# A quantising stage's scaling, dealt to three engines in a single-core image block

## Chip, core and metric

The kernel runs on one core of a Trainium2 chip. The metric is the device time of one execution in microseconds (us). The core has TensorE (PE in the profile), VectorE (DVE), ScalarE (ACT), GpSimd (POOL) and SyncE (SP), each with its own instruction queue; they wait for one another through semaphores.

## What is computed

One block works on an image `x` of 256 channels and 96 x 96 pixels (9,216 tokens). A normalised copy goes through a filter in the frequency domain, whose result gates a 1x1 convolution; then each token goes to one of eight experts. The part that matters here is the filter's quantising:

```python
x = jax.lax.stop_gradient(x_chw)
C, H, W = x.shape
a = jnp.abs(x)
mn = a.min(axis=(1, 2), keepdims=True)
ptp = a.max(axis=(1, 2), keepdims=True) - mn
q = jnp.floor(255.0 * (a - mn) / ptp)
f = jnp.fft.fftshift(jnp.fft.fft2(q), axes=(-2, -1))
...
m = m.at[crow - dr:crow + dr, ccol - dc:ccol + dc].set(1.0)
out = jnp.abs(jnp.fft.ifft2(jnp.fft.ifftshift(f * m, axes=(-2, -1))))
```

So each channel's magnitudes are scaled to 0 to 255 and rounded down; of the transform only the few lowest frequencies are needed, which the kernel gets by products with a small table.

## The kernel before

All stages run over 18 chunks of 512 tokens (`NCH`, `CHUNK`). A chunk in channel layout is a tile of 128 partitions x 2 halves of the channels (`KC`) x 512 tokens; `work_uc[0]` to `work_uc[3]` are four such buffers. `fc` holds the whole normalised image in this layout.

1. **First stage** (until about 84 us): `x` is loaded, turned to tokens, normalised (ScalarE L567 and GpSimd L468 take two of four tiles each), turned back (`turn_f`) and kept in `fc`; VectorE takes each channel's greatest and least magnitude. GpSimd also issues the "blank" writes here: `blank_slots(q)` (L474) writes one of eight slices of the table `slot_rows` in memory with a constant row. Slices 0 to 2 are issued in the last rounds of the stage, slices 3 to 7 right behind it.
2. **Range steps**: seven tiny VectorE instructions (L810 to L821) make each channel's scale, offset and bias in `qs`; each raises the semaphore `range_steps`.
3. **Quantising stage** (about 87 to 123 us), the one that changes. For chunk k: ScalarE's `magnitude` (L587) writes |fc| to `work_uc[k % 2]`; ScalarE's `scale_half` (L596) scales channel half 0 and VectorE's `scale_f` (L829) channel half 1, both into `work_uc[2 + k % 2]`; TensorE's `turn_q` transposes the chunk (eight transposes, L1203) into PSUM; VectorE's `levels` (L836) rounds it to bf16 in `qT`; TensorE's `sums` (L1245) multiplies with the table. On ScalarE the order is `magnitude` k, `scale_half` k-1; on VectorE `scale_f` k, `levels` k-1; on TensorE `turn_q` k, `sums` k-1. GpSimd has nothing to do in this stage.
4. **Wave stage** (128 to about 210 us): products (L1268), squares (ScalarE L604, L605), a sum on GpSimd (L491), a root (ScalarE L610), a split on VectorE (L884, L886) and the query product. GpSimd also issues six blank writes to `token_y` here (L496).
5. Gating, routing and scatter, then the experts from about 375 us, then the sum and the store.

Each queue is written out in order by hand: `unrolled` writes every round out, `pipeline` keeps a hardware loop of two chunks after a first few rounds. `hold` is a wait that, inside such a loop, is followed by an increment of a dummy semaphore (lines L68 and L70 in the profile):

```python
def hold(eng, semaphore, n, held):
    eng.wait_ge(semaphore, n)
    if not isinstance(n, int):
        eng.sem_inc(held, 1)
```

`past(k, n)` says whether chunk k has one n before it. `magnitude` of chunk k waits until the scalings of chunk k-2 are done, since it overwrites what they read; the scalings of chunk k wait until `turn_q` of chunk k-2 is done (`q_turned`).

Of the kernel before, what the change touches and what calls it, by code (L numbers as in the profile page):

```python
# [25 lines left out]
ALU = mybir.AluOpType  # L26
ACT = mybir.ActivationFunctionType
# [4 lines left out]
P = 128  # L32
# [3 lines left out]
CHUNK = CT * P  # L36
NCH = HW // CHUNK
# [11 lines left out]
ROWS = 12288  # L49
BLANK = 12  # L50
# [15 lines left out]
# [7 lines that stand above are left out]
def past(k, n):  # L73

    return not isinstance(k, int) or k >= n
# [26 lines left out]
def unrolled(n, turn, stages):  # L102

    for s in range(n + max(lag for lag, _ in stages)):
        for lag, stage in stages:
            k = s - lag
            if 0 <= k < n:
                stage(k, k % turn, lambda d, k=k: k // d)


def program(nc, x, wT, b_qv, gate_w, gate_b, w1, w2, b12T, fwd, inv, out):
    ctx = ExitStack()
    with ctx:
        def sem(name):
            return ctx.enter_context(nc.semaphore(name))

        def sb(name, shape, dt, where=ctx):
            return where.enter_context(nc.sbuf_tensor(name, shape, dt))
# [63 lines left out]
        qs = sb("qs", [P, 7, KC], F32, one)  # L182
# [59 lines left out]
        held = sem("held")  # L242
# [8 lines left out]
        range_steps = sem("range_steps")  # L251
        magnitudes = sem("magnitudes")
        scaled = sem("scaled")
        scaled_0 = sem("scaled_0")
        q_turned = sem("q_turned")
        qT_ready = sem("qT_ready")
        dft_done = sem("dft_done")
# [71 lines left out]
        work_uc = [t[:, :].rearrange("p (u n) -> p u n", u=KC) for t in work]  # L329
# [94 lines left out]
        def _(pool):  # L424
# [48 lines left out]
            def blank_slots(q):  # L473
                pool.dma_start(slot_rows.rearrange("(p r) c -> p r c", p=P)[:, q * BLANK:(q + 1) * BLANK, :],  # L474
                               blank[:, :, :].broadcast_to([P, BLANK, ROW])).then_inc(blanks, 16)
# [5 lines left out]
                    blank_slots(k - (NCH - 3))  # L481

            unrolled(NCH, 2, [(1, x_offset), (1, x_part), (1, blank_rows)])
            for q in range(3, ROWS // P // BLANK):
                blank_slots(q)

            def power(k, m, over):
                hold(pool, squared, k * 2 + 2, held)
# [48 lines left out]
        def _(act):  # L537
# [45 lines left out]
            def magnitude(k, m, over):  # L583
                if past(k, 2):
                    hold(act, scaled, k - 1, held)
                    hold(act, scaled_0, k - 1, held)
                act.activation(work_uc[m][:, :, :], fc[:, :, bass.ds(k * CHUNK, CHUNK)], ACT.Abs  # L587
                               ).then_inc(magnitudes, 1)

            def scale_half(k, m, over):  # L590
                hold(act, magnitudes, k + 1, held)
                if isinstance(k, int) and k == 0:
                    act.wait_ge(range_steps, 7)
                if past(k, 2):
                    hold(act, q_turned, k - 1, held)
                act.activation(work_uc[2 + m][:, 0, :], work_uc[m][:, 0, :], ACT.Identity, bias=qs[:, 6, 0:1],  # L596
                               scale=qs[:, 4, 0:1]).then_inc(scaled_0, 1)

            pipeline(act, NCH, 2, [(0, magnitude), (1, scale_half)])


# [140 lines left out]
        def _(dve):  # L742
# [82 lines left out]
            def scale_f(k, m, over):  # L825
                dve.wait_ge(magnitudes, k + 1)
                if past(k, 2):
                    dve.wait_ge(q_turned, k - 1)
                dve.tensor_scalar(work_uc[2 + m][:, 1, :], work_uc[m][:, 1, :], qs[:, 5, 1:2], qs[:, 4, 1:2],  # L829
                                  ALU.subtract, ALU.mult).then_inc(scaled, 1)  # L830

            def levels(k, m, over):
                dve.wait_ge(q_turned, k + 1)
                if past(k, 2):
                    dve.wait_ge(dft_done, k - 1)
                dve.tensor_scalar(qT[m][:, :, :], tokens_of(2 * m), ROUND, ROUND, ALU.add, ALU.subtract  # L836
                                  ).then_inc(qT_ready, 1)

            pipeline(dve, NCH, 2, [(0, scale_f), (1, levels)])


# [354 lines left out]
        def _(pe):  # L1196
            pe.wait_ge(made, MADE)

            def to_tokens(bank, src, count=P):

                for j in range(CT):
                    for u in range(KC):
                        last = pe.transpose(tokens_of(bank)[:, j, u * P:(u + 1) * P], src[:, u, j * P:(j + 1) * P],  # L1203
                                            ident[:, :])
                return last
# [28 lines left out]
            def turn_q(k, m, over):  # L1234
                pe.wait_ge(scaled, k + 1)
                pe.wait_ge(scaled_0, k + 1)
                if past(k, 2):
                    pe.wait_ge(qT_ready, k - 1)
                to_tokens(2 * m, work_uc[2 + m]).then_inc(q_turned, 1)

            def sums(k, m, over):
# [7 lines left out]
                last.then_inc(dft_done, 1)  # L1249

            pipeline(pe, NCH, 2, [(0, turn_q), (1, sums)])

            pe.wait_ge(coef_steps, 12)
# [270 lines left out]
```

## Time and profile before

| | |
|---|---|
| median of 3 runs | 956.56 us (955.69 to 956.76) |
| profiled execution, its time | 956.91 us |
| profiled execution, its span | 955.1 us |
| mean granted clock of TensorE | 0.928 of full speed |
| TensorE / VectorE / ScalarE / GpSimd busy | 89% / 73% / 64% / 29% |

The profile is of one execution. The span runs from the first to the last recorded instruction; the execution's own time is 1.8 us longer. Times in the rows are microseconds from the span's start unless marked ns. The letter q behind an engine (ACTq) is its instruction queue. "issue" in the chain is time in which the engine waited for nothing that the profile shows.

### The profile page before, as it was taken

The numbers are of one execution on the slowest core, as the hardware profiler recorded it, in microseconds if no ns is written. First come the engines' busy times: TensorE is split into PE (matmuls) and PEld (weight loads), VectorE is DVE, ScalarE is ACT, GpSimd is POOL, SyncE is SP. The second block draws the span as 40 slices with busy tenths as digits, with TensorE's granted clock in tenths as the row PEclk, the third lists the DMA queues.
The fourth block names the chain that finished last, engine by engine and source line by source line (L and its number), as shares of the span: only waits on it lengthen the run. The fifth ranks groups of instructions, "written<-read, shape, count | busy, mean of one in ns | idle before, by whom it ended". The sixth has DMA issues, their size and how long they took to land.

```text
span 955.1 us, 15111 instructions
## 1 busy us (share of the span) xinstructions
PE 845.8 (89%) x4958; PEld 562.9 (59%) x4958; DVE 696.1 (73%) x1577; ACT 607.1 (64%) x926; POOL 275.6 (29%) x294
## 2 busy tenths in 40 slices
PE   5655769999999987999999999999999999999375
PEld 4544638888888975555555555555555555554154
DVE  5997858988888872577777877777778777755553
ACT  5887846643444551687786776877867768766133
POOL 3335037540656553011112222111222221111300
PEclk9885969999999966999999999999999999999665
DMA  6459965500332115223123042231231421000299
GB/s 189 133 171 222 237 161 201 184 5 12 113 112 77 62 45 143 76 72 94 22 87 100 11 136 69 69 103 22 87 108 32 134 72 43 6 1 21 65 384 343
DMA packets 58533, 100.90 MB, mean 106 GB/s; under 512 B 6422, under 2 KB 37194, under 8 KB 58344
## 3 DMA queue, kind: packets, MB, share of 16 engines
q1 hardware_dynamic: 38936, 50.91, 17.9%
q0 software_dynamic: 13664, 38.93, 14.2%
q10 hardware_dynamic: 5872, 10.29, 2.8%
q8 instruction: 33, 0.54, 0.2%
q14 instruction: 28, 0.23, 0.1%
HBM read 51.76 MB, written 53.47 MB: 110 GB/s over the span
## 4 chain that ended last, share of the span: by engine, by line
PE 71%; DMA 6%; DVE 6%; issue 4%; ACT 3%; POOL 2%; ACTq 0%; DVEq 0%; POOLq 0%; SPq 0%
PE banks L1376 24%; PE banks L1393 24%; PE banks L1337 5%; PE banks L1276 3%; DMA out_dram<-planar 3%; PE banks L1406 2%; PE banks L1360 2%; PE banks L1329 2%; PE banks L1203 2%; PE banks L1211 2%; DVE hi L884 2%; DMA slot_rows<-ut,slot 2%; POOL slot_rows L506 1%; PE banks L1268 1%; ACT ut L567 1%
## 5 line engine op out<-in xcount | busy, mean ns | idle before, releaser
L1376 PE MATMUL banks<-x_hl,w_hl 128*128 128x480 f16 x1152 | 264.7, 366 | 0.0
L1393 PE MATMUL banks<-h_hl,w_hl 128*128 128x480 f16 x1152 | 264.2, 366 | 0.5 <-DVE y L1126 0.5
L517 POOL DMA_INDIRECT token_y<-y_rows,number x96 | 107.1, 1116 | 424.2 <-DVE y_rows L1144 402.4
L1117 DVE TENSOR_TENSOR h_hl<-h,h_hl 128x480 f16<-128x480 f32 x192 | 125.7, 655 | 132.8 <-ACT h L671 128.5
L670 ACT ACTIVATE h_hl<-banks,b_here,units 128x480 f16<-128x480 f32 x192 | 144.2, 751 | 122.2 <-PE banks L1376 120.0
L1393 PEld LDWEIGHTS banks<-h_hl,w_hl 128*128 128x128 f16 x1152 | 112.6, 98 | 121.4 <-issue 1.5
L1376 PEld LDWEIGHTS banks<-x_hl,w_hl 128*128 128x128 f16 x1152 | 112.9, 98 | 105.6 <-issue 0.4
L671 ACT ACTIVATE h<-banks,b_here,units 128x480 f32<-128x480 f32 x192 | 142.9, 744 | 0.0
L506 POOL DMA_INDIRECT slot_rows<-ut,slot x72 | 79.5, 1104 | 82.9 <-DVE slot L1007 66.4
L1337 PE MATMUL banks<-wv,fc 128*128 128x256 f32 x288 | 75.9, 393 | 0.0
L1203 PE MATMUL banks<-ident,work 128*128 128x128 f32 x288 | 46.5, 315 | 20.9 <-DMA work<-in_x 8.0
L491 POOL TENSOR_TENSOR work<-work,ut 128x1024 f32<-128x1024 f32 x18 | 43.1, 2395 | 70.0 <-ACT ut L605 46.2
L567 ACT ACTIVATE ut<-xt,shift,rstd 128x256 f32<-128x256 f32 x72 | 37.4, 590 | 35.8 <-DMA slot_rows<-ut,slot 30.4
L1276 PE MATMUL banks<-wq_hl,hi 128*128 128x256 f32 x288 | 58.5, 295 | 1.7 <-DVE lo L886 1.6
L745 DVE BATCH_NORM_STATS2 bn<-xt 128x6 f32<-128x256 f32 (+1 forms) x144 | 54.5, 414 | 0.3
L1211 PE MATMUL banks<-ident,total 128*128 128x128 f32 x144 | 30.3, 383 | 27.1 <-DVE total L1189 22.3
L1337 PEld LDWEIGHTS banks<-wv,fc 128*128 128x128 f32 x288 | 50.6, 195 | 5.2
L1203 PEld LDWEIGHTS banks<-ident,work 128*128 128x128 f32 x288 | 39.0, 164 | 23.8 <-issue 20.8
L1211 PE MATMUL banks<-ident,work 128*128 128x128 f32 x144 | 24.5, 325 | 28.3 <-ACT work L567 23.7
L1276 PEld LDWEIGHTS banks<-wq_hl,hi 128*128 128x128 f32 x288 | 46.0, 193 | 5.6 <-issue 2.0
L691 ACT ACTIVATE y_rows<-banks,prob 120x256 f32<-120x256 f32 x96 | 40.3, 471 | 12.4 <-PE banks L1406 7.9
L1068 DVE SCALAR_TENSOR_TENSOR w_hl<-w_raw,units,w_hl 128x512 f16<-128x512 f32 x64 | 45.5, 744 | 0.0
(157 smaller groups left out, 1378.4 us busy)
## 6 DMA issues: line engine op xcount, KB each, us to landing
w_raw<-in_w SPq DMA_DIRECT2D x16, 1024.0 KB, 6.0
slot_rows<-ut POOLq DMA_DIRECT2D x8, 1590.0 KB, 25.9
rows<-slot_rows SPq DMA_DIRECT2D x24, 496.9 KB, 6.9
work<-in_x SPq DMA_DIRECT2D x18, 512.0 KB, 3.7
token_y<-ut POOLq DMA_DIRECT2D x6, 1536.0 KB, 7.1
y_in<-token_y SPq DMA_DIRECT2D x18, 512.0 KB, 12.4
out_dram<-planar ACTq DMA_DIRECT2D x18, 512.0 KB, 6.2
ut<-in_inv SPq DMA_DIRECT2D x18, 96.0 KB, 2.0
```

The source lines that it names most:

```text
L506: pool.indirect_dma_start(out=slot_rows[:, :], out_offset=bass.IndirectOffsetOnAxis(slot[m % 3][:, j:j + 1], 0), in_=ut[:, m % 3 * CT + j, ...
L517: pool.indirect_dma_start(out=token_y[:, :], out_offset=bass.IndirectOffsetOnAxis(number[m % PAIR][:, j:j + 1], 0), in_=y_rows[m % 2][:, j ...
L670: act.activation(h_hl[f % 4][:, 0, :], part, ACT.Relu, bias=bias, scale=unit)
L671: act.activation(h32[f % 2][:, :], part, ACT.Relu, bias=bias, scale=unit).then_inc(h_ready, 1)
L745: dve.bn_stats(bn6[:, j, :], xt[:, bass.ds(k * CT + j, 1), :].rearrange("p j c -> p (j c)")).then_inc(done, 1)
L1117: dve.tensor_tensor(part[:, 1, :], h32[f % 2][:, :], part[:, 0, :], ALU.subtract).then_inc(h_lo, 1)
L1203: last = pe.transpose(tokens_of(bank)[:, j, u * P:(u + 1) * P], src[:, u, j * P:(j + 1) * P], ident[:, :])
L1211: last = pe.transpose(banks[:, bank + u, j * P:(j + 1) * P], src(j)[:, u * P:(u + 1) * P], ident[:, :])
L1276: pe.matmul(out_tile, a[:, u, :], w[:, b, u, :], start=n == 0, stop=False)
L1337: pe.matmul(o, fc[:, u, bass.ds(k * CHUNK + j * P, P)], wv[:, u, :], start=u == 0, stop=False)
L1376: last = pe.matmul(o, w1_hl[b][:, wp, u, f * P:(f + 1) * P], x_hl[m % 2][:, xp, u, :], start=n == 0, stop=n == 5)
L1393: last = pe.matmul(banks[:, 3 + u, 0:STEP], w2_hl[b][:, wp, f, u * P:(u + 1) * P], part[:, hp, :], start=f == 0 and wp + hp == 0, stop=f = ...
```

## The change

The scaling of a chunk is dealt out anew. GpSimd's new `scale_first` scales channel half 0 (all 512 tokens), ScalarE's `scale_half` now scales tokens 0 to 255 of channel half 1, and VectorE's `scale_f` tokens 256 to 511 of channel half 1. GpSimd's part has its own semaphore `scaled_1`, for which `turn_q` and `magnitude` wait besides the two that they waited for. The five blank writes that GpSimd issued ahead of the stage, one behind the other, are now issued one behind its part of every second chunk (0, 2, 4, 6, 8).

```diff
--- before.py
+++ after.py
@@ -252,6 +252,7 @@
         magnitudes = sem("magnitudes")
         scaled = sem("scaled")
         scaled_0 = sem("scaled_0")
+        scaled_1 = sem("scaled_1")
         q_turned = sem("q_turned")
         qT_ready = sem("qT_ready")
         dft_done = sem("dft_done")
@@ -481,8 +482,21 @@
                     blank_slots(k - (NCH - 3))
 
             unrolled(NCH, 2, [(1, x_offset), (1, x_part), (1, blank_rows)])
-            for q in range(3, ROWS // P // BLANK):
-                blank_slots(q)
+
+            def scale_first(k, m, over):
+                pool.wait_ge(magnitudes, k + 1)
+                if k == 0:
+                    pool.wait_ge(range_steps, 6)
+                if k >= 2:
+                    pool.wait_ge(q_turned, k - 1)
+                pool.tensor_scalar(work_uc[2 + m][:, 0, :], work_uc[m][:, 0, :], qs[:, 5, 0:1], qs[:, 4, 0:1],
+                                   ALU.subtract, ALU.mult).then_inc(scaled_1, 1)
+
+            def blank_more(k, m, over):
+                if k % 2 == 0 and 3 + k // 2 < ROWS // P // BLANK:
+                    blank_slots(3 + k // 2)
+
+            unrolled(NCH, 2, [(0, scale_first), (0, blank_more)])
 
             def power(k, m, over):
                 hold(pool, squared, k * 2 + 2, held)
@@ -584,6 +598,7 @@
                 if past(k, 2):
                     hold(act, scaled, k - 1, held)
                     hold(act, scaled_0, k - 1, held)
+                    hold(act, scaled_1, k - 1, held)
                 act.activation(work_uc[m][:, :, :], fc[:, :, bass.ds(k * CHUNK, CHUNK)], ACT.Abs
                                ).then_inc(magnitudes, 1)
 
@@ -593,8 +608,8 @@
                     act.wait_ge(range_steps, 7)
                 if past(k, 2):
                     hold(act, q_turned, k - 1, held)
-                act.activation(work_uc[2 + m][:, 0, :], work_uc[m][:, 0, :], ACT.Identity, bias=qs[:, 6, 0:1],
-                               scale=qs[:, 4, 0:1]).then_inc(scaled_0, 1)
+                act.activation(work_uc[2 + m][:, 1, 0:CHUNK // 2], work_uc[m][:, 1, 0:CHUNK // 2], ACT.Identity,
+                               bias=qs[:, 6, 1:2], scale=qs[:, 4, 1:2]).then_inc(scaled_0, 1)
 
             pipeline(act, NCH, 2, [(0, magnitude), (1, scale_half)])
 
@@ -826,8 +841,8 @@
                 dve.wait_ge(magnitudes, k + 1)
                 if past(k, 2):
                     dve.wait_ge(q_turned, k - 1)
-                dve.tensor_scalar(work_uc[2 + m][:, 1, :], work_uc[m][:, 1, :], qs[:, 5, 1:2], qs[:, 4, 1:2],
-                                  ALU.subtract, ALU.mult).then_inc(scaled, 1)
+                dve.tensor_scalar(work_uc[2 + m][:, 1, CHUNK // 2:], work_uc[m][:, 1, CHUNK // 2:], qs[:, 5, 1:2],
+                                  qs[:, 4, 1:2], ALU.subtract, ALU.mult).then_inc(scaled, 1)
 
             def levels(k, m, over):
                 dve.wait_ge(q_turned, k + 1)
@@ -1234,6 +1249,7 @@
             def turn_q(k, m, over):
                 pe.wait_ge(scaled, k + 1)
                 pe.wait_ge(scaled_0, k + 1)
+                pe.wait_ge(scaled_1, k + 1)
                 if past(k, 2):
                     pe.wait_ge(qT_ready, k - 1)
                 to_tokens(2 * m, work_uc[2 + m]).then_inc(q_turned, 1)
```

## Rows read from the trace of the kernel before

**Rows 1.** The page's first part: busy time, share of the span, instructions of each engine.
```profile
PE 845.8 (89%) x4958; PEld 562.9 (59%) x4958; DVE 696.1 (73%) x1577; ACT 607.1 (64%) x926; POOL 275.6 (29%) x294
```

**Rows 2.** The chain of waits, 113 to 117 us: start, duration, what.
```profile
114.82 0.80 ACT work L596
115.62 0.23 issue
```

**Rows 3.** Timeline, 115.5 to 119 us: start, duration, engine, line, operation, idle before.
```profile
115.81 1.06 ACT L587 ACTIVATE work<-fc 128x1024 f32 x1 [0.20 <-ACT work L596]
...
115.85 1.09 PE L1203 MATMUL banks<-ident,work 128*128 128x128 f32 x8 [0.78 <-ACT work L596]
...
116.77 0.43 PE L1245 MATMUL banks<-basis_f,qT 128*128 x8
116.77 0.80 ACT L596 ACTIVATE work<-work,qs 128x512 f32<-128x512 f32 x1
116.97 1.22 DVE L836 TENSOR_SCALAR qT<-banks 128x1024 bf16<-128x1024 f32 x1 [0.35 <-PE banks L1203]
...
117.67 1.06 PE L1203 MATMUL banks<-ident,work 128*128 128x128 f32 x8 [0.47 <-issue]
117.77 1.06 ACT L587 ACTIVATE work<-fc 128x1024 f32 x1 [0.20 <-ACT work L596]
```

**Rows 4.** Timeline, 96.9 to 99 us, VectorE's and ScalarE's instructions.
```profile
96.95 0.54 DVE L829 TENSOR_SCALAR work<-work,qs 128x512 f32<-128x512 f32 x1
...
97.41 1.22 DVE L836 TENSOR_SCALAR qT<-banks 128x1024 bf16<-128x1024 f32 x1
...
98.15 1.06 ACT L587 ACTIVATE work<-fc 128x1024 f32 x1 [0.20 <-ACT work L596]
98.54 0.54 DVE L829 TENSOR_SCALAR work<-work,qs 128x512 f32<-128x512 f32 x1
```

**Rows 5.** Groups by line and shape, 20 to 130 us: busy us, mean ns, idle before.
```profile
L468 POOL TENSOR_SCALAR work<-xt,rstd,shift 128x256 f32<-128x256 f32 x32 | 17.6, 560 | 1.7
...
L567 ACT ACTIVATE work<-xt,shift,rstd 128x256 f32 x28 | 15.3, 592 | 2.6 <-POOL shift L461 2.4 <-issue 0.2
...
L596 ACT ACTIVATE work<-work,qs 128x512 f32<-128x512 f32 x18 | 14.3, 799 | 1.8 <-DVE qs L821 1.8
...
L456 POOL TENSOR_SCALAR below<-mv 128x4 f32<-128x4 f32 x15 | 3.3, 222 | 18.3 <-DVE mv L751 18.2
...
L844 DVE CAST wq_hl<-ut 128x512 fp32r<-128x512 f32 x1 | 0.4, 418 | 0.0
```

**Rows 6.** Queue instructions of `hold`'s two lines: ns min/median/max, first and last start.
```profile
L68 ACTq EVENT_SEMAPHORE  x348: 17/38/1647, 18.2 to 890.6; - x174
...
L70 ACTq EVENT_SEMAPHORE  x213: 17/17/17, 19.8 to 951.8; - x107
```

**Rows 7.** Timeline, GpSimd and VectorE in the wave stage.
```profile
143.01 2.38 POOL L491 TENSOR_TENSOR work<-work,ut 128x1024 f32<-128x1024 f32 x1 [1.23 <-DVE lo L886]
...
145.03 0.91 DVE L884 CAST hi<-work 128x1024 fp32r<-128x1024 f32 x1
...
145.33 1.24 POOL L496 DMA_DIRECT2D token_y<-ut  x1
...
209.35 0.68 DVE L884 CAST hi<-work 128x1024 fp32r<-128x1024 f32 x1
```

**Rows 8.** Timeline, 70 to 101 us, the start of the quantising stage.
```profile
80.12 6.14 POOL L474 DMA_DIRECT2D slot_rows<-ut  x6
...
87.11 1.00 DVE L829 TENSOR_SCALAR work<-work,qs 128x512 f32<-128x512 f32 x2
...
88.25 3.79 PE L1203 MATMUL banks<-ident,work 128*128 128x128 f32 x16 [5.67 <-DVE work L829]
```

**Rows 9.** Stretches of 10 us: busy of each engine, PEclk, DMA share, GB/s.
```profile
84.00:94.00 10.00, 5.75 (x32) 5.43 (x33) 7.29 (x15) 7.63 (x9) 2.27 (x3) 0.50 1.02 234
...
114.00:124.00 10.00, 7.08 (x88) 6.15 (x86) 8.84 (x12) 5.84 (x7) 0.00 (x0) 1.00 1.02 232
124.00:134.00 10.00, 4.47 (x13) 1.24 (x14) 2.77 (x15) 3.17 (x4) 2.27 (x1) 0.54 0.49 115
```

## The prediction, made before the changed kernel was run

> **What bounds the kernel now.** I read the page first: TensorE is busy for 89% of the span and VectorE for 73%, GpSimd for 29% [rows 1]. These are averages over very different stages, so I went to the stage that the change touches. It runs from about 87 us (first scaling) to about 123 us (last `levels`): 18 chunks, each with `magnitude` and a half of the scaling on ScalarE, the other half of the scaling and `levels` on VectorE, then `turn_q` and `sums` on TensorE.
>
> The chain of waits says what sets the pace: from chunk to chunk it goes from TensorE's transposes back to ScalarE's L596 and a short gap [rows 2]. The timeline of one chunk shows why. `magnitude` starts at 115.81, the scaling at 116.77, the next `magnitude` at 117.77 [rows 3]: ScalarE's period is 1.96 us, and it is a closed loop inside ScalarE. The scaling starts 0.96 after `magnitude`, takes 0.80, and then `magnitude` waits 0.20 for the semaphores, of which its own engine's `scaled_0` comes last (it asks for chunk k-2, and that scaling ended only just before). The others have air: VectorE ran at 1.59 us a chunk when it was itself the last (two scalings at 96.95 and 98.54 with `levels` at 97.41 between [rows 4]), and TensorE needs 1.09 + 0.43 us at full clock [rows 3]. So what is taken from ScalarE here comes off the end, until another engine binds; everything behind the stage is started by it.
>
> **What the change takes from ScalarE.** L596 goes from 512 to 256 elements. The same engine, function and operands (ACTIVATE with a scale and a bias from SBUF) at 256 are in L567, 592 ns, against 799 ns at 512 [rows 5]: minus 0.207 us for each chunk.
>
> **What it adds to ScalarE.** A third `hold` ahead of `magnitude`, on `scaled_1`. It stands behind the `scaled_0` that is released last, so it is paid in full, each time: a wait of 38 ns as its median row shows and an increment of 17 ns [rows 6], 0.055 us. Bounds: 0.034 (both at 17 ns) and 0.09 (if one of the 35 ns register operations is needed too). New period if ScalarE still binds: 0.96 + 0.592 + 0.20 + 0.055 = 1.81 us, against 1.96: 0.15 us per chunk, in a range of 0.12 to 0.17.
>
> **VectorE.** L829 goes from 512 to 256 elements. Its slope is taken from the copy-like operations that run in its place with GpSimd quiet: 0.42 us for 512 elements (L844) and 0.68 for 1024 (the last L884): 0.52 ns per element [rows 5, 7], so 0.54 - 0.13 = 0.41 us. Its own cycle falls from 1.59 to 1.46 us. It is not on the path, so this is worth nothing by itself, but it leaves 1.81 - 1.46 = 0.35 us of slack.
>
> **GpSimd.** It gets 128x512 per chunk. Its `tensor_scalar` with two scalars from SBUF takes 560 ns for 256 elements, and 222 ns for 4 [rows 5]: 1.34 ns per element, so 0.90 us for 512. Upper bound 1.12 (two of 256), lower bound 0.56 (no more than one of 256). Beside it, after each even chunk from 0 to 8, one blank write is issued: six of them in a row took 6.14 us, 1.02 each [rows 8]. Two chunks cost 2 x 0.90 + 1.02 and some waits, about 3.1 us, under the 3.62 that two chunks take. GpSimd does not bind by load.
>
> **The lock between VectorE and GpSimd.** This is what speaks against the change. In the wave stage L884, which takes 0.68 us alone, starts at 145.03 while GpSimd's L491 runs (143.01 + 2.38 = 145.39), and ends at 145.94: 0.55 after GpSimd's end [rows 7]. So it stood until GpSimd was through. L829 is of the same kind, one input, SBUF to SBUF. It will stand still when it meets GpSimd's scaling, by up to 0.90 us. L836 (`levels`) reads PSUM and takes 1.22 us for 1024 elements [rows 3], about twice as long as L884 for as many; I take it as free of this.
>
> Does it meet it? Let A be the start of `magnitude` k+1. A semaphore reaches the next engine about 0.10 us after the end (the turn at 117.67 after the scaling that ends at 117.57 [rows 3]), so GpSimd starts at A + 1.06 + 0.10 = A + 1.16. The turn of k-1 starts 0.10 to 0.23 after ScalarE's scaling [rows 2, 3], which ended 0.255 before A, and `levels` k-1 starts 1.12 after the turn (116.97 after 115.85 [rows 3]): about A + 1.03. VectorE comes to its scaling k+1 1.13 later (98.54 after 97.41 [rows 4]), at A + 2.16 to A + 2.2; GpSimd is through at A + 1.16 + 0.90 = A + 2.06, 0.1 to 0.15 us before. After a blank write GpSimd is 0.1 to 0.3 late, and the two touch for as long: inside VectorE's 0.35 us of slack. With 1.12 us for GpSimd they touch by 0.1 in each chunk, inside it too. So I price the lock at nothing in the steady part.
>
> The issue of a blank write beside VectorE's scaling: L496 was issued at 145.33 in the middle of that L884, took 1.24 us as each of its six did, and L884 ended as it does without it [rows 7]. Nothing is added. The Trainium skill says otherwise ("SBUF — State Buffer", the box on "DVE blocks DMA"): GpSimd can't write descriptors while VectorE runs an operation on two ports. The trace shows no such wait in L496. By the rule each of the five issues would be up to 0.4 us longer, VectorE's next scaling would stand as much longer, and the gain would be some 0.5 us smaller.
>
> **The start of the stage** is where it costs. VectorE starts its first two scalings at 87.11 [rows 8], and GpSimd is released by the range step just ahead of them (`range_steps` at 6), within 0.1 us of the same time. If GpSimd is first, VectorE's part of chunk 0 ends at 88.0 + 0.27 and the first turn starts at 88.4; if VectorE's two are first, GpSimd ends at 88.75 and the turn starts at 88.95; it was 88.25. Then GpSimd issues the first blank write (1.02 us [rows 8], or 1.24 as L496's) ahead of its part of chunk 1, which is ready at 90.1 to 91.0; `magnitude` 3 waits for that, and starts at 90.2 to 91.1. TensorE runs at half clock (1.2 GHz) until about 94 us (0.50 in the row of 84 to 94 [rows 9]), and its turns of 1.9 us (3.79 for two [rows 8]) keep chunks 2 to 4 where they were or 0.15 to 0.7 later. Turn 1 starts at 90.3 to 91.1, turn 2 about 2.2 later (1.9 and the rest of `sums`), over at 94.4 to 95.1; `levels` 2 starts with its end and VectorE's scaling 4 is over 1.13 + 0.41 later, at 96.0 to 96.6; `magnitude` 6 waits for that, and `magnitude` 7 comes 1.81 later, at 97.9 to 98.5 us, against 98.15 before [rows 4]: a gain of 0.3 to a loss of 0.3.
>
> **The blank writes.** Eight are issued, the last at about 86 before (the six from 80.12 take 6.14 us [rows 8]), now at about 104. The DMA engines are full from 84 to 124 and about half of the next 10 us [rows 9]: what was issued by 86 kept them at work for over 40 us. Three blanks are out by 81, at some 7 us each; the fourth comes at 88 to 89, when about one and a half are left, and from then on GpSimd issues one in 3.6 us. The transfers don't run dry and end where they ended; who waits for them stands behind the wave stage. Nothing.
>
> **The sum.** From `magnitude` 7 to 17: 10 x 0.15 = 1.5. The start: 0.3 gained to 0.3 lost, taken as 0. The last turn but one follows ScalarE's own scaling, which is shorter by 0.2: 0.2. Together 1.7 us (1.2 to 2.3 with the bounds). The stage behind starts that much earlier and is the same. The profiled execution has a span of 955.1 and a time of 956.91, so 953.4 and 955.2; the median of the runs is 0.35 below that execution, so 954.9 there.
>
> **Rivals.**
> A. Main case: ScalarE still binds at 1.81 us. 954.3 to 955.4. Chance 0.55. For it: a closed loop inside one engine.
> B. More than that: the added hold is hidden, and ScalarE's whole 0.207 x 18 = 3.7 us comes through but for what the start and the unhidden rest take (0.2 to 1.4): 956.56 - 3.5 to 956.56 - 2.3, 953.1 to 954.3. For it: the waits are issued while others run; against: this one stands behind the last release. Chance 0.20.
> C. The change does nothing in sum: what ScalarE gives, the start (0.7 late, the clock rising as much later) and the touches after blank writes take back. 955.5 to 957.5. Chance 0.12.
> D. The other side: GpSimd and VectorE fall into step. If GpSimd starts more than 0.24 us after `levels`, it is still at work when VectorE comes to its scaling, which then stands, ends late, and makes the next `levels` late. At worst VectorE's cycle is 1.46 + 0.90 = 2.36 us, 0.40 over today's: 16 x 0.40 = 6.4 us slower, 963; it decides as soon as the stand is over 0.5 us a chunk (1.46 + 0.50 = 1.96). 958.5 to 963. For it: the margin is 0.15 us. Against: the same turn that lets `levels` go lets GpSimd go. Chance 0.13.
> The Trainium skill states the lock of D as a rule ("SBUF — State Buffer", who interferes with whom): whichever of the two starts first keeps the shared ports for its whole instruction. The trace agrees, with the 0.55 us above.
>
> **How the numbers follow.** A difference under 0.2% (1.9 us, 954.65 to 958.5) can't be told from none. Of A a third lies under 954.65, two thirds above; with B that is 0.38 faster; two thirds of A and C give 0.49 same; D is 0.13 slower. The range leaves out the low end of B and D: 953.3 to 957.8. A's own range is 954.3 to 955.4.
>
> **What would show it.** In the profile after: L596's successor at 0.59 us, `magnitude` to `magnitude` at 1.81 us between 98 and 116 us (not 1.76, 1.96 or more); GpSimd's scaling at 0.90 us; VectorE's scaling at 0.41 us in most chunks and up to 1.3 in the first two; the chain of waits still over ScalarE; the first blank ahead of GpSimd's part of chunk 1; the wave stage's first product some 1.7 us earlier than before. I am wrong if VectorE's scaling lasts 0.9 us or more in the steady part, if GpSimd's takes over 1.3, or if the clock, in this stage or in the next, rises later by more than the work before it moved.

## The result: slower by 0.9%, and the profile after

The changed kernel took 965.04 us (median of 4 runs, 964.21 to 965.61) against 956.29 us for the kernel before on the same chip: a ratio of 1.0092, 95% interval 1.0077 to 1.0106. That is 8.75 us slower, outside the predicted range and on the other side of the forecast of 1.7 us gained.

The groups of the quantising stage in the profile after (line, engine, operation, shapes, count, busy us, mean ns, idle before) answer to [rows 5]. L492 is GpSimd's new part, L844 VectorE's, L611 ScalarE's, L602 `magnitude`, L475 the blank writes, L1218 `turn_q`, whose idle time is split by what ended it:

```profile
L492 POOL TENSOR_SCALAR work<-work,qs 128x512 f32<-128x512 f32 x18 | 37.3, 2081 | 6.5 <-DVE qs L836 6.0 <-PE banks L1218 0.3
...
L602 ACT ACTIVATE work<-fc 128x1024 f32 x14 | 14.9, 1061 | 11.9 <-POOL work L492 11.9
L844 DVE TENSOR_SCALAR work<-work,qs 128x256 f32<-128x256 f32 x18 | 11.9, 668 | 0.0
L611 ACT ACTIVATE work<-work,qs 128x256 f32<-128x256 f32 x18 | 10.4, 585 | 1.8 <-DVE qs L836 1.8
...
L475 POOL DMA_DIRECT2D slot_rows<-ut x5 | 5.4, 1083 | 0.0
```

```profile
L1218 PE MATMUL banks<-ident,work 128*128 128x128 f32 x144 | 24.8, 329 | 19.8 <-POOL work L492 15.5 <-DVE work L844 3.6 <-ACT work L611 0.7
```

ScalarE's part takes 0.585 us, as forecast (0.59). GpSimd's takes 2.08 us, where the prediction had 0.90 and an upper bound of 1.12. The timeline of three chunks behind the last blank write answers to [rows 3]:

```profile
115.64 14.41 POOL L492 TENSOR_SCALAR work<-work,qs 128x512 f32<-128x512 f32 x7 [0.28 <-PE banks L1218]
...
119.97 1.07 ACT L602 ACTIVATE work<-fc 128x1024 f32 x1 [0.50 <-POOL work L492]
...
120.05 1.09 PE L1218 MATMUL banks<-ident,work 128*128 128x128 f32 x8 [0.62 <-POOL work L492]
...
122.03 1.07 ACT L602 ACTIVATE work<-fc 128x1024 f32 x1 [0.51 <-POOL work L492]
...
122.32 0.41 DVE L844 TENSOR_SCALAR work<-work,qs 128x256 f32<-128x256 f32 x1
...
124.08 1.06 ACT L602 ACTIVATE work<-fc 128x1024 f32 x1 [0.50 <-POOL work L492]
```

GpSimd runs seven scalings without a break, 2.06 us each, and every `magnitude` waits 0.50 for it, where it waited 0.20 for ScalarE itself [rows 3]. The chain of waits there is GpSimd from chunk to chunk and no longer ScalarE [rows 2]:

```profile
119.75 1.44 POOL work L492
121.20 0.61 issue
121.81 1.39 POOL work L492
```

While blank writes are issued the period of two chunks is 5.2 us: two scalings of 2.07 and one issue of 1.08. And the start of the stage, beside [rows 8]:

```profile
86.93 1.10 DVE L844 TENSOR_SCALAR work<-work,qs 128x256 f32<-128x256 f32 x2
87.01 2.21 POOL L492 TENSOR_SCALAR work<-work,qs 128x512 f32<-128x512 f32 x1 [6.00 <-DVE qs L836]
...
89.18 1.09 POOL L475 DMA_DIRECT2D slot_rows<-ut  x1
89.34 1.06 ACT L602 ACTIVATE work<-fc 128x1024 f32<-128x1024 f32 x1 [1.63 <-POOL work L492]
...
89.37 1.94 PE L1218 MATMUL banks<-ident,work 128*128 128x128 f32 x8 [6.97 <-POOL work L492]
```

The first turn starts at 89.37, not at 88.25; the second, behind a blank write and another scaling, at 92.54. TensorE's granted clock fell back to 1.2 GHz for a part of the stage, 0.84 in the mean of both stretches from 94 to 114 (busy time of PE, PEld, DVE, ACT and POOL, then the granted clock, as in [rows 9]); before, with a turn every 1.96 us and not every 2.6, it was at 2.4 GHz throughout.

```profile
94.00:104.00 10.00, 6.51 (x64) 6.07 (x63) 7.66 (x8) 5.69 (x9) 9.90 (x7) 0.84 1.03 237
104.00:114.00 10.00, 6.37 (x64) 5.96 (x63) 8.05 (x8) 5.74 (x9) 9.90 (x7) 0.84 1.02 234
```

GpSimd was at work for 9.90 of each 10 us there, so the slower turns cost the stage little: GpSimd's only wait for a turn in the whole stage is the 0.28 us in the row at 115.64. The wave stage begins at 137.16 us, 9.38 us later than before (127.78). The profiled execution took 964.21 us, 7.3 more than the one before: some 2 us come back between the gating stage (9.1 us late) and the experts (6.9 us late), which I could not attribute.

The sum of the stage's loss: the first turn starts 1.1 us later; five issues of 1.08 in GpSimd's queue are 5.4; and the 17 chunks behind the first take 2.06 us each in place of 1.92 (before, the first turn started at 88.25 and the last at 120.96), 2.3. That is 8.8 of the 9.4; the wait of 0.28 is part of the rest.

### The profile page after: what moved, and what is told of

Read it like the earlier page. It is cut to its first block, busy times and chain, and to the rows that moved or that the text cites. A ratio compares the mean times of both kernels' runs of the same rounds, so it can differ in the third digit from the quotient of the medians.

```text
span 961.7 us, 15169 instructions
## 1 busy us (share of the span) xinstructions
PE 845.3 (88%) x4958; PEld 564.0 (59%) x4958; DVE 698.6 (73%) x1577; ACT 603.1 (63%) x926; POOL 312.2 (32%) x312
## 4 chain that ended last, share of the span: by engine, by line
PE 67%; DVE 6%; DMA 5%; issue 5%; POOL 4%; ACT 3%; ACTq 0%; DVEq 0%; POOLq 0%; SPq 0%
PE banks L1392 24%; PE banks L1409 24%; PE banks L1353 4%; PE banks L1292 3%; DMA out_dram<-planar 3%; POOL work L492 3%; PE banks L1422 2%; PE banks L1376 2%; PE banks L1226 2%; DVE hi L899 2%; PE banks L1345 2%; DMA slot_rows<-ut,slot 2%; POOL slot_rows L520 1%; ACT ut L581 1%; ACT planar L746 1%
## 5 line engine op out<-in xcount | busy, mean ns | idle before, releaser
L1218 PE MATMUL banks<-ident,work 128*128 128x128 f32 x288 | 50.5, 334 | 27.8 <-POOL work L492 15.5
L1218 PEld LDWEIGHTS banks<-ident,work 128*128 128x128 f32 x288 | 42.3, 175 | 30.7 <-issue 23.0
L1226 PE MATMUL banks<-ident,work 128*128 128x128 f32 x144 | 24.0, 320 | 27.4 <-ACT work L581 23.0
```

Of the source, the lines that this page charges most:

```text
L1226: last = pe.transpose(banks[:, bank + u, j * P:(j + 1) * P], src(j)[:, u * P:(u + 1) * P], ident[:, :])
```

## Experiments

The runs below are from three chips; each kernel is compared with runs of the kernel before on its own chip. Where an expectation speaks of a call, it means the runs on one of these chips. In the cuts of code, `...` stands for what is left out, and the waits and increments between the added instructions are left out too.

**First chip: form, length or company?** Why does GpSimd take 2.08 us for 512 elements, if L468 takes 0.56 for 256 [rows 5]? L468 multiplies and adds; the new part subtracts and multiplies. The probe puts 22 more instructions into the kernel before, where GpSimd is idle: three times each of the first seven below and once the last. `to` and `src` are tiles that the stage doesn't use; `four`, `five` and `six` are the columns of `qs` with the scale, the offset and the bias of channel half 0:

```diff
+pool.tensor_scalar(to[:, 0:512], src[:, 0:512], five, four, ALU.subtract, ALU.mult)
+pool.tensor_scalar(to[:, 0:512], src[:, 0:512], four, six, ALU.mult, ALU.add)
+pool.tensor_scalar(to[:, 0:256], src[:, 0:256], five, four, ALU.subtract, ALU.mult)
+pool.tensor_scalar(to[:, 0:256], src[:, 0:256], four, six, ALU.mult, ALU.add)
+pool.tensor_scalar(to[:, 0:512], src[:, 0:512], 0.5, 2.0, ALU.subtract, ALU.mult)
+pool.tensor_scalar(to[:, 0:512], src[:, 0:512], six, four, ALU.add, ALU.mult)
+pool.tensor_scalar(to[:, 0:512], src[:, 0:512], 0.5, None, ALU.mult)
...
+pool.tensor_scalar(to[:, :], src[:, :], four, six, ALU.mult, ALU.add)
```

> The kernel before, with 22 extra scalings on GpSimd into a free buffer beside the quantising stage, where GpSimd was idle: subtract then multiply, multiply then add, and add then multiply, on 512 and 256 elements, with scalars from SBUF and as constants. By the theory of the form (GpSimd is slow where the operations are subtract and multiply, and L468 was fast since it multiplies and adds): subtract-multiply takes 2.06 us at 512 and about 1.1 at 256, multiply-add 0.56 at 256 and 0.9 to 1.1 at 512. By the theory of the length (an instruction over 256 elements falls to a slower rate): both forms take 2.06 at 512 and 0.56 at 256. By the theory of the company (the neighbours' locks or the descriptor writes make it slow): nothing depends on form or length, and the durations scatter between 0.9 and 2.2.

Its rows in the same order (ns min/median/max, first and last start):

```profile
L495 POOL TENSOR_SCALAR ut<-xt,qs x3: 2084/2226/2609, 87.3 to 107.5; 128x512 f32<-128x512 f32 x3
...
L497 POOL TENSOR_SCALAR ut<-xt,qs x3: 769/769/771, 90.0 to 109.7; 128x512 f32<-128x512 f32 x3
...
L499 POOL TENSOR_SCALAR ut<-xt,qs x3: 1272/1398/1461, 90.9 to 110.6; 128x256 f32<-128x256 f32 x3
...
L501 POOL TENSOR_SCALAR ut<-xt,qs x3: 556/556/557, 92.3 to 112.1; 128x256 f32<-128x256 f32 x3
...
L503 POOL TENSOR_SCALAR ut<-xt x3: 1926/1967/1987, 92.9 to 112.7; 128x512 f32<-128x512 f32 x3
...
L505 POOL TENSOR_SCALAR ut<-xt,qs x3: 765/814/815, 94.9 to 114.8; 128x512 f32<-128x512 f32 x3
...
L507 POOL TENSOR_SCALAR ut<-xt x3: 1498/1557/1602, 95.8 to 115.7; 128x512 f32<-128x512 f32 x3
...
L510 POOL TENSOR_SCALAR ut<-xt,qs x1: 1196/1196/1196, 117.3 to 117.3; 128x1024 f32<-128x1024 f32 x1
```

The form decides. Multiply-add takes 0.556, 0.769 and 1.196 us for 256, 512 and 1024 elements, 0.83 ns per element; subtract-multiply takes 2.1 to 2.6 for 512 elements where multiply-add takes 0.77, beside the same neighbours and a few microseconds apart. The length is not it (256 elements are slow too, 1.27 to 1.46), nor the company.

**Multiply-add in the changed kernel:**

```diff
-pool.wait_ge(range_steps, 6)
+pool.wait_ge(range_steps, 7)
-pool.tensor_scalar(..., qs[:, 5, 0:1], qs[:, 4, 0:1], ALU.subtract, ALU.mult).then_inc(scaled_1, 1)
+pool.tensor_scalar(..., qs[:, 4, 0:1], qs[:, 6, 0:1], ALU.mult, ALU.add).then_inc(scaled_1, 1)
```

> The changed kernel with GpSimd's part as multiply then add (scale and bias, as ScalarE has them) in place of subtract then multiply, released one range step later. By the theory of the form: GpSimd's scaling falls to 0.9 to 1.1 us, GpSimd stops binding, the chunk's period is 1.8 us as ScalarE's loop allows, and the time is 954 to 956 us. By the theories of length or company: 2.06 us as before, and 965.

Measured: 954.37 us against 956.17, ratio 0.9984 (0.9975 to 0.9994). One pair of operations (with the one range step, of some 0.2 us, that it waits for besides) is worth about 1.1% of the kernel: 1.0092 against 0.9984. Its groups, and four lines of its timeline:

```profile
L492 POOL TENSOR_SCALAR work<-work,qs 128x512 f32<-128x512 f32 x18 | 14.0, 780 | 18.2 <-ACT work L602 11.3 <-DVE qs L836 6.2 <-PE banks L1218 0.4
...
L844 DVE TENSOR_SCALAR work<-work,qs 128x256 f32<-128x256 f32 x18 | 9.1, 509 | 0.0
```

```profile
94.57 1.07 POOL L475 DMA_DIRECT2D slot_rows<-ut  x1
94.83 0.89 DVE L844 TENSOR_SCALAR work<-work,qs 128x256 f32<-128x256 f32 x1
...
108.55 0.77 POOL L492 TENSOR_SCALAR work<-work,qs 128x512 f32<-128x512 f32 x1 [1.12 <-ACT work L602]
...
109.16 1.06 ACT L602 ACTIVATE work<-fc 128x1024 f32 x1 [0.28 <-ACT work L611]
109.55 0.41 DVE L844 TENSOR_SCALAR work<-work,qs 128x256 f32<-128x256 f32 x1
...
110.99 1.06 ACT L602 ACTIVATE work<-fc 128x1024 f32 x1 [0.28 <-ACT work L611]
```

This is the kernel that the prediction described: period 1.83 us (109.16 to 110.99), `magnitude` waiting 0.28 for ScalarE itself, and VectorE's scaling at 0.41 us where it comes after GpSimd's. But the row at 94.83 is new: VectorE's scaling takes 0.89 beside the issue of a blank write that began before it, and ends 0.08 us behind that issue (95.72 after 95.64).

**The same work in two pieces of 256**, operations as in the change:

```diff
+for n in range(2):
+    part = slice(n * (CHUNK // 2), (n + 1) * (CHUNK // 2))
+    last = pool.tensor_scalar(work_uc[2 + m][:, 0, part], work_uc[m][:, 0, part], ..., ALU.subtract, ALU.mult)
```

> The changed kernel with GpSimd's 512 elements in two instructions of 256, same operations. By the theory of the length: two of 0.56, about 1.1 us in all, and the time is 954 to 957 us. By the theory of the form: two of about 1.1 us, 2.1 to 2.3 in all, and 965 to 969 us.

Measured: 972.39 us, ratio 1.0167 (1.0150 to 1.0184); the pieces take 1.24 us each, 2.5 in all. The length is ruled out a second time, and the time is worse than expected, since the second piece adds 0.4 us.

**The blank writes back ahead of the stage**, nothing else changed back:

```diff
+for q in range(3, ROWS // P // BLANK):
+    blank_slots(q)
-unrolled(NCH, 2, [(0, scale_first), (0, blank_more)])
+unrolled(NCH, 2, [(0, scale_first)])
```

> The changed kernel with the five blank writes issued ahead of the stage again, as in the kernel before. If GpSimd binds and the blanks stand in its queue, the five issues of 1.08 us come off the stage: 5 x 1.08 less the 0.2 us by which ScalarE's or VectorE's turn then comes, 4.5 to 5.4 us earlier, so 959.5 to 960.5 us. If the blanks fell into time that GpSimd had anyway, 965.

Measured: 960.78 us, ratio 1.0050 (1.0033 to 1.0068), so 4.0 us (0.0042 x 956, by the intervals about 2 to 6) of the 8.8 are the blank writes in GpSimd's queue, where 4.5 to 5.4 were expected; the wave stage begins at 131.6 us, 5.5 earlier than in the changed kernel. GpSimd's scaling is as long as before (2.08 us): the issues of the blank writes beside it don't make it slow. And TensorE's granted clock was 1.00 in all stretches from 94 to 124 us here, so the 0.5% that are left are not the clock's in this stage.

**A second chip** (kernel before: 962.44). More forms first, the same way as before, twice each of the first seven and once the last:

```diff
+pool.tensor_scalar(to[:, 0:512], src[:, 0:512], four, four, ALU.mult, ALU.mult)
+pool.tensor_scalar(to[:, 0:512], src[:, 0:512], four, five, ALU.mult, ALU.subtract)
+pool.tensor_scalar(to[:, 0:512], src[:, 0:512], five, six, ALU.subtract, ALU.add)
+pool.tensor_scalar(to[:, 0:512], src[:, 0:512], five, six, ALU.add, ALU.add)
+pool.tensor_scalar(to[:, 0:512], src[:, 0:512], four, None, ALU.mult)
+pool.tensor_scalar(to[:, 0:512], src[:, 0:512], 0.5, 2.0, ALU.mult, ALU.add)
+pool.tensor_scalar(to[:, 0:512], src[:, 0:512], 0.0, 1.0, ALU.max, ALU.min)
...
+pool.tensor_scalar(to[:, :], src[:, :], five, four, ALU.subtract, ALU.mult)
```

> The kernel before with 15 extra scalings on GpSimd, as in the first probe, in other forms on 512 elements: multiply-multiply, multiply-subtract, subtract-add, add-add, one multiply alone, multiply-add with constants, max-min; and subtract-multiply once on 1024. If only what holds a subtract is slow: the multiply alone, multiply-multiply, add-add and max-min take about 0.8 us, and what holds a subtract 2.1. But the first probe had a multiply alone at 1.56, so the other theory is that a few pairs (multiply-add, add-multiply) are quick and all else is slow: then all here but multiply-add take 1.5 us or more. The 1024 take about 3.7 by the slope of 256 to 512.

```profile
L495 POOL TENSOR_SCALAR ut<-xt,qs x2: 764/1023/1282, 86.8 to 99.5; 128x512 f32<-128x512 f32 x2
...
L497 POOL TENSOR_SCALAR ut<-xt,qs x2: 2092/2166/2239, 88.2 to 100.3; 128x512 f32<-128x512 f32 x2
...
L501 POOL TENSOR_SCALAR ut<-xt,qs x2: 2077/2077/2077, 92.6 to 105.1; 128x512 f32<-128x512 f32 x2
...
L503 POOL TENSOR_SCALAR ut<-xt,qs x2: 1652/1736/1819, 94.8 to 107.3; 128x512 f32<-128x512 f32 x2
...
L505 POOL TENSOR_SCALAR ut<-xt x2: 619/641/663, 96.7 to 109.0; 128x512 f32<-128x512 f32 x2
...
L507 POOL TENSOR_SCALAR ut<-xt x2: 1924/1930/1935, 97.4 to 109.7; 128x512 f32<-128x512 f32 x2
...
L510 POOL TENSOR_SCALAR ut<-xt,qs x1: 3947/3947/3947, 111.7 to 111.7; 128x1024 f32<-128x1024 f32 x1
```

Multiply-multiply is quick too (0.76; its first, at the stage's start, 1.28 beside VectorE's). Add-add and max-min are slow though they hold no subtract, as is one multiply alone (1.5 to 1.8 in both probes). So neither expectation is right: the quick ones here are multiply-add, add-multiply and multiply-multiply, all others that I tried are slow. Subtract-multiply of 1024 takes 3.95, against 2.08 for 512: 3.65 ns per element, 4.4 times multiply-add's.

**Multiply-add with the blanks ahead**, both edits above together:

> Multiply-add on GpSimd, and the five blank writes ahead of the stage. In the run with multiply-add alone VectorE's scaling took 0.87 us beside each blank and 0.40 without, and the wave stage waited 1.7 us for a load of the table behind the late blanks. If both cost time: 0.5 to 2.5 us less than that run's 954.4, so 952 to 954. If both were covered: 954.4.

Measured: 961.54 us, ratio 0.9992 (0.9978 to 1.0005), not told apart from no change; the expected 952 to 954 were counted from the first chip, and this one is 6.3 us slower with the kernel before. The stage did end earlier: wave stage at 125.69, against 127.48 for the kernel before with the second probe in it. But look at the wave stage's third chunk (timeline):

```profile
125.69 1.89 PE L1282 MATMUL banks<-ut,waves 96*128 96x512 f16 x4 [0.52 <-DVE waves L890]
...
127.81 22.10 SPq L356 DMA_DIRECT2D ut<-in_inv  x5
...
128.78 1.86 PE L1282 MATMUL banks<-ut,waves 96*128 96x512 f16 x4 [1.20 <-ACT work L617]
...
138.93 1.89 PE L1282 MATMUL banks<-ut,waves 96*128 96x512 f16 x4 [8.28 <-DMA ut<-in_inv]
```

It waited 8.28 us for a load of the inverse table, issued at 127.81 (the row covers five such loads, this being the first). On this chip the blank writes' transfers still filled the DMA engines then (share 1.0 at about 200 GB/s up to 138 us), and the load came through with their end. The kernel before with the second probe in it has the same wait at the same place:

```profile
140.15 1.89 PE L1294 MATMUL banks<-ut,waves 96*128 96x512 f16 x4 [7.64 <-DMA ut<-in_inv]
```

So of the 1.8 us by which the wave stage began earlier, 1.2 are left at its third chunk (138.93 against 140.15).

**Own semaphore last.** The kernel of the last run, with the waits ahead of `magnitude` in another order:

```diff
 hold(act, scaled, k - 1, held)
-hold(act, scaled_0, k - 1, held)
 hold(act, scaled_1, k - 1, held)
+hold(act, scaled_0, k - 1, held)
```

> The kernel of the run before this one in the list (multiply-add, blanks ahead), with the waits ahead of magnitude in another order: the own engine's semaphore, which comes last, is waited for last, so that the wait for GpSimd's is passed while the scaling still runs. If the third hold costs 0.08 us a chunk as read from ScalarE's gap (0.28 against 0.20): the gap falls to 0.20, the period from 1.83 to 1.75, and the time by 1.0 to 1.4 us. If the gap has another cause: nothing.

Measured: 960.24 us, ratio 0.9976 (0.9963 to 0.9989), 2.3 us under the kernel before; this and multiply-add alone, on the first chip, are the two versions that beat the kernel before beyond the interval. ScalarE's timeline:

```profile
105.99 1.06 ACT L600 ACTIVATE work<-fc 128x1024 f32 x1 [0.20 <-ACT work L609]
106.95 0.59 ACT L609 ACTIVATE work<-work,qs 128x256 f32<-128x256 f32 x1
107.74 1.06 ACT L600 ACTIVATE work<-fc 128x1024 f32 x1 [0.20 <-ACT work L609]
```

The gap is 0.20 again and the period 1.75, as expected: the third hold costs 0.08 us where it stands behind the last release and nothing ahead of it. The stage as a whole gained less than the 1.0 to 1.4 us expected: the wave stage begins at 125.28, 0.41 earlier than without this edit, and its third chunk, behind a wait of 8.6 us for the table, at 138.86, 0.07 earlier. So the 1.3 us between the two medians (0.16%) are not shown to be this edit's, and they lie inside the two intervals.

**Only two engines.** `scale_half` and `scaled_0` are taken out, VectorE scales all of half 1, GpSimd half 0 by multiply-add, blanks ahead:

```diff
-pipeline(act, NCH, 2, [(0, magnitude), (1, scale_half)])
+pipeline(act, NCH, 2, [(0, magnitude)])
-dve.tensor_scalar(work_uc[2 + m][:, 1, CHUNK // 2:], work_uc[m][:, 1, CHUNK // 2:], ...
+dve.tensor_scalar(work_uc[2 + m][:, 1, :], work_uc[m][:, 1, :], ...
```

> ScalarE takes no part in the scaling: GpSimd scales channel half 0 by multiply-add, VectorE all of half 1 as in the kernel before, blanks ahead. If ScalarE's loop is what sets the pace and the lock costs nothing in the steady part: VectorE binds at 1.59 us a chunk, 0.37 under the 1.96 of before, 4 to 6 us in all: 951 to 953. If VectorE and GpSimd fall into step and stand by turns (both are released by the same end of magnitude or of the turn): 1.59 + 0.77 = 2.36 us a chunk, 962 or more.

Measured: 960.97 us, ratio 0.9989 (0.9973 to 1.0004). That is 1.5 us less than the kernel before, where 4 to 6 were expected. In its timeline two chunks take 3.6 us, and the odd turn waits for GpSimd:

```profile
109.10 0.54 DVE L831 TENSOR_SCALAR work<-work,qs 128x512 f32<-128x512 f32 x1
109.27 1.01 POOL L491 TENSOR_SCALAR work<-work,qs 128x512 f32<-128x512 f32 x1 [0.40 <-PE banks L1205]
...
110.44 1.09 PE L1205 MATMUL banks<-ident,work 128*128 128x128 f32 x8 [0.45 <-POOL work L491]
```

In every second chunk GpSimd's scaling starts while VectorE's runs and takes 1.01 instead of 0.77. So here the lock does cost, 0.24 us in two chunks, and the period is 1.80 us, not 1.59; what makes up the rest of that was not tested. Its wave stage begins at 125.64, with three engines it was 125.69, and the same table wait (7.9 us) stands behind it.

**A third chip** (kernel before: 960.20): **is there a floor behind the stage?** A floor would be an earliest time, set by the end of the blank writes, at which the wave stage can go on. Three of the five blank slices are moved on into the wave stage, in the kernel before, in the two-engine kernel and in the three-engine one with its own semaphore last:

```diff
-for q in range(3, ROWS // P // BLANK):
+for q in range(3, 5):
     blank_slots(q)
...
 def blank_tokens(k, m, over):
+    if k in (4, 8, 12):
+        blank_slots(4 + k // 4)
```

> The kernel before, with three of the eight blank slices issued in the wave stage and not ahead of the quantising stage. Theory of the floor (the table's load for the third chunk of the wave stage lands only when the blanks that were issued before it are through, so that the stage can't start in earnest before that): nothing on a chip where the queue drains at 128 us, as in the first profile, and 6 to 9 us faster on one where it drains at 138 us, as on the chip of the last call, where the kernel before took 962.4 us. Without a floor: the same as before on either, or up to 1 us more for the later issues.

> ScalarE out of the scaling (the last kernel of the call before), and three blank slices in the wave stage. By the theory of the floor the 2 to 3 us by which the quantising stage ends earlier now reach the end: 2 to 3 us less than the kernel before with the same move. Without a floor: as the kernel without the move, about 1 us under the kernel before.

> All three engines scale, GpSimd by multiply-add, own semaphore waited for last, and three blank slices in the wave stage. By the theory of the floor: 2 to 3 us less than the kernel before with the same move. Without a floor: about 2 us under the kernel before.

> The changed kernel with multiply-add on GpSimd once more, beside the others on one chip. Its blanks are issued late, up to about 102 us. By the theory of the floor: 1.0 to 1.8 us under the kernel before on a chip that drains at 128 us, and the same as before on one that drains at 138 us, since both wait for the same blanks.

| kernel | us | ratio to before | interval |
|---|---|---|---|
| before, three slices later | 961.97 | 1.0027 | 1.0010 to 1.0045 |
| two engines, three slices later | 959.16 | 0.9996 | 0.9980 to 1.0011 |
| three engines, three slices later | 959.67 | 0.9997 | 0.9976 to 1.0018 |
| multiply-add alone, again | 960.80 | 1.0006 | 0.9990 to 1.0021 |

The last row fits a floor: the kernel that gained 0.16% on the first chip gains nothing here, and its wave stage waits for the table (waited for, us in total, times, longest):

```profile
PE banks L1284 <- DMA ut<-in_inv: 6.9, 1, 6.9
```

The first row does not: with three slices later the DMA engines have almost nothing to move from 114 to 126 us, and the long wait is gone, but the loads now meet the moved slices further on,

```profile
PE banks L1270 <- DMA ut<-in_inv: 5.7, 3, 3.1
```

and the kernel before became slower by 0.27%, where 6 to 9 us less were expected. Against that kernel the two with GpSimd's part are faster by 2.8 and 2.3 us in the medians, as the floor's expectations had it; but they are also 1.0 and 0.5 us under the kernel before with its slices in place, inside the intervals, and 1.0 is what the other theory gave for two engines. So these four runs don't settle whether there is a floor. What the traces show is a wait of 7 to 9 us for a load behind the blanks on these two chips, which takes back a part of what the stage gives, and that moving the blanks is no cure.

## Why the prediction was wrong

**What ScalarE gives up: right.** 0.585 us for 256 elements, 0.214 less.

**The third hold: 0.08 us**, inside its bounds of 0.034 to 0.09, above the 0.055 taken. With it the period of the form that fits the prediction, multiply-add, is 1.83 (1.81 forecast).

**The step that failed: GpSimd's 0.90 us.** "Its `tensor_scalar` with two scalars from SBUF takes 560 ns for 256 elements, and 222 ns for 4" took L468's price for an instruction with another pair of operations. The instruction and the kinds of its operands were the same; the operations were not: L468 is multiply-add and the new part subtract-multiply. The price was 2.08 us, 1.18 more. The bounds of 0.56 and 1.12 were both scaled from the same row, so they bounded the length and not the operation. Everything that followed, "GpSimd does not bind by load" first of all, hangs on it: 2 x 2.08 + 1.08 = 5.24 us for two chunks (5.2 measured), against the 3.62 that I gave them and the 3.93 of before. Taken with 2.08, the prediction's own sums would have given the sign. (For multiply-add 0.90 was too long as well: the slope came from 4 and 256 elements, and 512 take 0.77.)

Undoing this one thing, with the rest of the change in place, gave 954.37 us, 0.5 from the forecast of 954.9. The mechanism is the one that was forecast: `magnitude` 7 starts at 98.19 us (97.9 to 98.5 forecast), and from there to `magnitude` 17 it takes 18.3 us in place of 19.6, 1.3 less where 1.5 was forecast. That the end comes so close is in part luck. The wave stage begins 1.4 us earlier and not 1.7, its third chunk, behind the wait for the table, 0.9 (133.04 against 133.94), and on the third chip the same kernel gained nothing.

**The blank writes: wrong in place.** I had them free. With GpSimd binding they cost 4.0 us by the experiment; with multiply-add they fit in GpSimd's time, as forecast, and what they cost there is VectorE's, next.

**The issue of a blank beside VectorE's scaling: wrong.** I read from [rows 7] that nothing is added, since L884 ended at its usual distance. There L884 had started ahead of the issue. Where the issue is first, VectorE's scaling takes 0.87 to 0.89 in place of 0.41 (four times in the multiply-add kernel, at 94.83 for one), each time ending 0.08 to 0.09 us behind the issue. From its first turn to the wave stage that kernel takes 38.1 us, and 37.7 with the blanks ahead (on the second chip): issuing late costs about 0.4 us in all. The Trainium skill's rule in "SBUF — State Buffer" (who interferes with whom) is that whichever starts first keeps the shared pair of ports for its whole instruction. Both rows agree with it, if the issue of a DMA from GpSimd counts as such an instruction: 0.48 us here.

**The lock in the steady part: right for the division forecast.** GpSimd is through before VectorE comes, 0.41 us for VectorE in each of the last nine chunks of the multiply-add kernel. It is a matter of order: with two engines GpSimd came second in every other chunk and took 1.01 us.

**Rival D** had the sign, and neither the size (958.5 to 963 against 965.04) nor the mechanism. It let VectorE and GpSimd stand for each other; in fact VectorE's scaling did stand in the changed kernel, up to 1.22 us long, but of TensorE's idle time ahead of its turns 15.5 us ended with GpSimd's scaling and 3.6 with VectorE's: GpSimd bound by its own length.

**"The transfers don't run dry and end where they ended": right, but not nothing.** I asked whether later issues would let the queue run dry; I did not ask what waits behind them. The wave stage's third table load does: on the other two chips it landed only as they ended. In the first profile the drain ended at about 128 us, just ahead of need; with the stage 1.4 us earlier in the multiply-add kernel it was already waited for:

```profile
133.04 1.89 PE L1284 MATMUL banks<-ut,waves 96*128 96x512 f16 x4 [1.66 <-DMA ut<-in_inv]
```

On the other two chips it was waited for 7 to 9 us, on one of them in the kernel before too (with the second probe in it), and on the second chip that hides 0.2 to 0.9 us of the 1.8 to 2.2 that the stage gives (wave stage against its third chunk, three kernels).

**"The stage behind is the same":** the wave stage began 9.4 us late and the kernel ended 8.75 us late in the medians; the difference was not traced.

## What to carry to other kernels

Price an operation that is moved to GpSimd by a row with the same operations, not only the same instruction and shape; if there is none, take the slowest pair that any row shows as the upper bound, and ask whether the engine would then bind. A scaling can be written as scale and bias or as shift and scale: here one took 0.77 us and the other 2.08. And before a stage is made shorter, look at what its end waits for behind it: a load queued behind earlier transfers can take back a part of the gain.

## What the runs showed of the hardware

- GpSimd's `tensor_scalar` on fp32 from SBUF, 512 elements on 128 partitions: 0.77 us for multiply-add, 0.77 to 0.82 for add-multiply, 0.76 for multiply-multiply (1.28 beside VectorE's first scalings; 0.62 to 0.66 for multiply-add with constants); 1.5 to 1.8 for a single multiply; 1.9 to 2.3 for subtract-multiply, multiply-subtract, subtract-add, add-add and max-min (2.6 once, beside VectorE's two first scalings). Per element 0.83 ns for multiply-add against 3.65 for subtract-multiply. The Trainium skill's "GPSIMD Engine Reference" (4.1, engine selection) has one-input work at roughly line-rate. Multiply-add agrees (0.83 ns is one cycle of the 1.2 GHz that the same page gives in 1, specifications), subtract-multiply is 4.4 times as slow, and there the rows decide.
- A wait and an increment behind the semaphore that comes last cost ScalarE 0.08 us a round; ahead of it, nothing (0.28 against 0.20 us).
- VectorE's `tensor_scalar` of 256 elements takes 0.87 to 0.89 us and not 0.41 where GpSimd's issue of a blank write began before it.
- The chips differed in how fast the blank writes drained: about 235 GB/s and done at 128 to 130 us on the first, 200 to 210 GB/s and done at 136 to 138 us on the two others. The kernel before took 956.2, 962.4 and 960.2 us on them; that the drain makes this difference is not shown, though on the second the wave stage's third chunk starts 6.2 us later than in the first profile (140.15 against 133.94).
